# Four slots for the gates' output, and the attention's output projection in another PSUM bank

## The edit

`gates_out` and the semaphores of its stores get four slots in place of two, so ScalarE waits, before it writes a slot, for the store of the tile four before. In attention `out_ps` moves to the upper half of the bank of `PtT_ps`. With it the wait for `att_res_added` moves from the read-out to the transpose of Pt, and the projection waits for the copy `PtT_made` in place of `o_raw_made`. The third stage waits for the last `att_res_added` once more, at its second tile.

```diff
-        gates_out = sb("gates_out", [P, 2, 2, d_model])
+        gates_out = sb("gates_out", [P, 4, 2, d_model])
...
-                    sp.dma_start(gates_by_tile[t.row], gates_out[:, t.slot]).then_inc(gates_stored[t.slot], 16)
+                    sp.dma_start(gates_by_tile[t.row], gates_out[:, t.ring]).then_inc(gates_stored[t.ring], 16)
...
-                    high_low = halves_of(gates_out[:, t.slot])
+                    high_low = halves_of(gates_out[:, t.ring])
...
-                    after_dma(act, gates_stored, t, lag=2)
-                    nc.scalar.activation(gates_out[:, t.slot, 1], logsig[:, t.slot], ACT.Exp, scale=GATE)
-                    nc.scalar.activation(halves_of(gates_out[:, t.slot])[:, 0], logsig[:, t.slot], ACT.Copy
+                    after_ring_dma(act, gates_stored, t, lag=4)
+                    nc.scalar.activation(gates_out[:, t.ring, 1], logsig[:, t.slot], ACT.Exp, scale=GATE)
+                    nc.scalar.activation(halves_of(gates_out[:, t.ring])[:, 0], logsig[:, t.slot], ACT.Copy
...
                         pe.wait_ge(S["PtT_made"], tiles)
+                        pe.wait_ge(S["att_res_added"], tiles)
...
-            o_ps, out_ps = bank_o[:, 0:D], bank_o[:, D:2 * D]
-            PtT_ps = bank_PtT[:, 0:D]
+            o_ps = bank_o[:, 0:D]
+            PtT_ps, out_ps = bank_PtT[:, 0:D], bank_PtT[:, D:2 * D]
...
                     after(pe, S["o_raw_made"], t, lag=1)
-                    after(pe, S["att_res_added"], t, lag=4)
                     with_state(t, o_ps, PtT[:, t.slot], 1, S["Hv_made"], masked[:, t.slot, :, 1],
...
-                    after(pe, S["o_raw_made"], t, lag=-3)
+                    after(pe, S["PtT_made"], t, lag=-4)
                     after(pe, S["att_res_added"], t, lag=1)
                     three(out_ps, lambda p, k: oT[:, t.slot, p, k], lambda p, k: wo_hl[:, p, k],
...
                     after(pe, S["PtT_made"], t, lag=1)
+                    after(pe, S["att_res_added"], t, lag=5)
                     for a in range(PAIRS):
...
-        gates_stored = pair("gates_stored")
+        gates_stored = four("gates_stored")
```

More of the change, by code:

```diff
@@ L544, in finish_stores @@
                 def finish_stores():
+                    if in_first:
+                        for r in range(4):
+                            sp.wait_ge(gates_stored[r], 16 * tiles // 4)
                     for s in range(2):
@@ L547, in finish_stores @@
                             sp.wait_ge(qkvf_stored[s], 16 * tiles // 2)
-                            sp.wait_ge(gates_stored[s], 16 * tiles // 2)
                         sp.wait_ge(out_stored[s], 16 * (base + tiles) // 2)
@@ L944, in begin @@
                 def begin():
+                    for r in range(4):
+                        sp.wait_ge(gates_stored[r], 16 * 8)
                     for s in range(2):
                         sp.wait_ge(qkvf_stored[s], 16 * 16)
-                        sp.wait_ge(gates_stored[s], 16 * 16)
                         sp.wait_ge(out_stored[s], 16 * 16)
```

## What the kernel has to compute

```python
def _gsa_recurrence(q, k, v, s, g, scale):
    def step(carry, inp):
        hk, hv = carry
        q_t, k_t, v_t, s_t, g_t = inp
        ge = jnp.exp(g_t)
        hk = hk * ge[:, :, None, :] + k_t[..., :, None] * s_t[..., None, :]
        logits = jnp.einsum('bhk,bhkm->bhm', q_t * scale, hk)
        p = jax.nn.softmax(logits, axis=-1)
        hv = hv * ge[..., :, None] + s_t[..., :, None] * v_t[..., None, :]
        o_t = jnp.einsum('bhm,bhmv->bhv', p, hv)
        return ((hk, hv), o_t)
...
# attention, H = 4 heads of 64
q = _swish((x @ Wq).reshape(b, t, H, K))
k = _swish((x @ Wk).reshape(b, t, H, K))
v = (x @ Wv).reshape(b, t, H, V)
f = jax.nn.log_sigmoid((x @ Wf).reshape(b, t, H, M)) / GATE_LOGIT_NORMALIZER
s = 1.0 - jnp.exp(f)
o = _gsa_recurrence(q, k, v, s, f, scale=K ** (-0.5))
o = o * jax.lax.rsqrt(jnp.mean(o * o, axis=-1, keepdims=True) + NORM_EPS) * g_norm_w
return o.reshape(b, t, H * V) @ Wo
...
# feed-forward, d1 = 16 groups of 64
lr = xf @ m1
mask_logits = jnp.einsum('bl,lxy->bxy', lr, m2) + mb
quant_mask = jnp.argmax(mask_logits, axis=-1)
w = w1p[j, quant_mask]
mid = jnp.einsum('ai,aji->aj', xf, w)
relu = jax.nn.relu(mid)
v = w2p[j, quant_mask]
res = jnp.einsum('ai,aij->aj', relu, v) + b2
...
x = x + 0.5 * _L0_ffn_ref(_layernorm(x), ...)
x = x + _L0_attn_ref(_layernorm(x), ...)
x = x + 0.5 * _L0_ffn_ref(_layernorm(x), ...)
```

## The kernel as it stood

| | |
|---|---|
| median of 3 runs | 3170.24 us (3163.51 to 3170.76) |
| profiled execution | 3169.87 us, its span 3168.1 us |
| granted TensorE clock over the span | 0.989 |
| TensorE matmuls busy | 2972.7 us (94%) |
| VectorE busy | 2672.8 us (84%) |
| GpSimd busy | 1975.6 us (62%) |
| ScalarE busy | 1712.7 us (54%) |
| first stage, 100 to 1280 us, 116 tiles | TensorE 1118.05, VectorE 1018.65, ScalarE 867.77, GpSimd 905.27 us busy of 1180, clock 1.00 |
| attention, 1400 to 2350 us | TensorE 894.62, VectorE 756.10, ScalarE 516.61, GpSimd 545.50 us busy of 950, clock 0.99 |
| third stage, 2400 to 3100 us | TensorE 700.00 us busy of 700, clock 1.00 |

### Profiler output for the unedited kernel

The page is one execution under the profiler, slowest core; times in us unless marked ns, Lnnn a source line. Parts: engine busy times, 40 slices in busy tenths (PEclk is TensorE's granted clock), DMA queues, the critical chain, the costliest instruction groups (busy, mean ns, idle before and its releaser), DMA issues. The chain is left out here.

```text
span 3168.1 us, 99842 instructions
## 1 busy us (share of the span) xinstructions
PE 2972.7 (94%) x34112; PEld 2583.9 (82%) x34112; DVE 2672.8 (84%) x4369; ACT 1712.7 (54%) x4296; POOL 1975.6 (62%) x3063
## 2 busy tenths in 40 slices
PE   3999999999999999979999999999899999999999
PEld 3777777778777777758888888888788888888888
DVE  6888888888888888747787788878799999999998
ACT  2677777777777777765555555555322222222222
POOL 4677777777777777535555555555555555555553
PEclk8999999999999999989999999999899999999999
DMA  3444444444444444445566666666433333333332
GB/s 89 106 121 130 131 129 129 125 131 131 123 128 131 132 129 123 128 150 164 164 171 166 170 173 173 173 170 170 107 81 73 75 78 74 79 73 75 77 74 62
DMA packets 796453, 387.13 MB, mean 122 GB/s; under 512 B 584660, under 2 KB 730452, under 8 KB 796376
## 3 DMA queue, kind: packets, MB, share of 16 engines
q1 hardware_dynamic: 796376, 386.13, 45.9%
HBM read 184.55 MB, written 134.22 MB: 101 GB/s over the span
## 5 line engine op out<-in xcount | busy, mean ns | idle before, releaser
L757 PE MATMUL banks<-ffn_xT_hl,w_hl 128*128 128x128 f16 x12288 | 730.2, 219 | 0.0
L493 PE MATMUL banks<-w_hl,midT_hl 128*128 128x256 f16 x6144 | 714.5, 273 | 5.1 <-DVE low_hl L678 4.5
L757 PEld LDWEIGHTS banks<-ffn_xT_hl,w_hl 128*128 128x128 f16 x12288 | 704.8, 98 | 3.9 <-issue 0.5
L493 PEld LDWEIGHTS banks<-w_hl,midT_hl 128*128 128x128 f16 x6144 | 596.7, 98 | 75.4 <-DVE midT_hl L672 6.8
L651 DVE TENSOR_TENSOR_SCAN runmax<-restart,banks 128x1024 f32<-128x1024 f32 x256 | 585.5, 2287 | 8.1 <-PE banks L737 0.2
L298 POOL TENSOR_TENSOR ffn_xT_hl<-ffn_xT,ffn_xT_hl 128x256 f16<-128x256 f32 x256 | 178.0, 695 | 455.1 <-ACT ffn_xT_hl L293 455.1
L672 DVE SCALAR_TENSOR_TENSOR midT_hl<-banks,midT_hl 128x1024 f16<-128x1024 f32 x256 | 311.3, 1216 | 146.0 <-ACT midT_hl L590 143.9
L656 DVE TENSOR_TENSOR step<-runmax 128x1024 bf16<-128x1024 f32 x256 | 344.8, 1347 | 8.9
L590 ACT ACTIVATE midT_hl<-banks 128x1024 f16<-128x1024 f32 x256 | 259.6, 1014 | 148.1 <-PE banks L769 147.8
L493 PE MATMUL banks<-wqkfv_hl,att_xT_hl 128*128 128x512 f16 (+1 forms) x1536 | 293.2, 327 | 0.6 <-ACT qkvf_out L603 0.6
L1030 ACT ACTIVATE prob<-logit,minus_top 128x64 f32<-128x64 f32 x512 | 173.0, 339 | 163.0 <-DVE minus_top L1094 163.0
(11 more groups left out here) (137 smaller groups left out, 6693.6 us busy)
## 6 DMA issues: line engine op xcount, KB each, us to landing
projected<-qkvf_out SPq DMA_DIRECT2D x128, 384.0 KB, 2.4
qkv<-projected SPq DMA_DIRECT2D x128, 384.0 KB, 3.3
ffn_xT<-ffn_blocks SPq DMA_DIRECT2D x1024, 32.0 KB, 2.0
gates_d<-gates_out SPq DMA_DIRECT2D x128, 256.0 KB, 2.8
gates<-gates_d SPq DMA_DIRECT2D x128, 256.0 KB, 3.5
x_in<-in_L_attn_x SPq DMA_DIRECT2D x128, 128.0 KB, 2.6
x_res<-in_L_attn_x SPq DMA_DIRECT2D x128, 128.0 KB, 2.2
x<-x_out SPq DMA_DIRECT2D x128, 128.0 KB, 2.2
```

Of the source, the lines that this page charges most:

```text
L493: last = nc.tensor.matmul(dst, left(lp, k), right(rp, k), start=(k == 0 and lp == rp), stop=(k == blocks - 1 and lp == 1))
L757: nc.tensor.matmul(mid_ps[t.slot][:, cols], w1_hl[:, wp, k, cols], xT_hl[:, t.ring, xp, k], start=(c % PER_BANK == 0 and k == 0 and wp == xp),
```

## Expected

The prediction took a VectorE and ScalarE loop of 9.8 us per tile to bound the first stage once the store wait went. 3170 - 47 (first stage) - 10 (attention) = 3113 us, range 3091 to 3138 us.

## Timing with the edit

The edit saved 2.3% of the run time.

The changed kernel takes 3094.64 us (median of 4 runs, 3093.34 to 3099.32) against 3169.75 us before (4 runs): ratio 0.977, 95% interval 0.9753 to 0.9787, 75 us less. The profiled execution took 3093.34 us, its span is 3091.5 us, the granted clock 0.989 as before.

The account below looks back on a forecast made before the run.

Parts of the forecast that it names:

- TensorE's floor: First stage: TensorE alone, without its 61.9 us of waits, would need 9.64 us per tile, a gain of 68 us.
- 10 us for attention: Attention: the read-out's 20.5 us wait for VectorE's finishing operation shrinks by at most 14 us, part taken back: 10 us.
- The main cause: First stage: ScalarE's 269.4 us wait for the store two tiles before makes TensorE wait 61.9 us; four slots remove it.
- a loop over VectorE and ScalarE: First stage: the wait for logsig replaces the store's wait, 9.8 us per tile against 10.17 us, gaining 47 us.
- The third stage is untouched: Third stage: the change neither gains nor costs time there; no term in the sum.
- The stated way to the other side: First stage stretches to 10.17 us per tile or beyond, Pt's transpose loses the read-out's gain: about 3175 us; slower 0.02.

## Review

### Why the prediction held in direction and range, and where its steps failed

The forecast was 3113 us, with a range of 3091 to 3138 us, and the measured time is 3094.64 us: faster, as said, but by 75 us and not by 57 us. It lies near the lower end of the range. The prediction's other figures, 68 us for TensorE's floor and 10 us for attention, would have given 3092 us; that this is so near is in part luck, since the floor's gain was too small by 7 us and attention's 10 us did not come.

**The main cause: as said.** In the first stage ScalarE stood still before its gate activation at nearly every tile, 269.4 us over 116 tiles, until the store of the tile two before had landed. SyncE's queue issues that store last in its step, behind the eight moves of transposed blocks and the store of q, k and v; in the stretch around 710 us it was issued here:

```profile
706.87 0.34 SPq L535 DMA_DIRECT2D gates_d<-gates_out  x1
```

From issue to landing these stores took 2.8 us in the median (2.5 to 4.5 us), so by this estimate it landed at about 709.67 us, and the activation began at 709.68 us. So ScalarE came late to the copy that TensorE waits for, which cost TensorE 61.9 us there and 73.3 us in the whole run. With four slots TensorE's wait for that copy is 7.2 us in the whole run, and the first stage is 75.1 us shorter. With the four slots alone the kernel took 3089.4 us. With the four slots and ScalarE waiting again for the store two back it took 3167.62 us, ratio 0.9992 (0.9983 to 1.0002): the time hangs on that wait alone. Whether an earlier place in the queue would have removed the wait with two slots was not tried.

**The step that failed: what would replace the wait.** The prediction took a loop over VectorE and ScalarE as the new limit, at 9.8 us per tile. It saw a logsig end at 708.21 us and a gate activation begin at 709.68 us and put the one before the other. The stages' offsets say otherwise. In step s VectorE does the logsig of tile s-6, in the list of stages `(gate_logsig, -6)`, and ScalarE the gate activation of tile s-6, `(gate_high, -6)`, but VectorE has logsig near the head of its step and ScalarE has the gate activation at the end of its own. The logsig that ends at 708.21 us is therefore of the tile after, and the one that the activation needs was made a step earlier. In the changed kernel the activation begins at 707.53 us, before the logsig beside it at 708.19 us, without a wait. From the statistics' first and last start a tile takes 1211.3/127 = 9.54 us, and TensorE sets that. With a wait for the next tile's logsig added a tile takes 1237.2/127 = 9.74 us and the kernel 3114.27 us. So the loop was priced nearly right (9.8 us), but it isn't in the program.

**The floor was mis-sized too.** The prediction gave TensorE's floor as 9.64 us per tile and 68 us of gain, from 61.9 us of waits in 1180 us. The change won 75.1 us in that stage, of which the wait for the copy gave 66.1 us (73.3 to 7.2 us in the whole run). The rest was hidden in the busy time. From 200 to 1200 us the rows of engine totals say (busy us and count of TensorE's matmuls, then of its weight loads, then the other engines, granted clock, DMA), first before and then after:

```profile
200.00:1200.00 1000.00, 946.68 (x11178) 784.58 (x11176) 862.91 (x1278) 735.31 (x1372) 769.87 (x1176) 1.00 0.48 129
```

```profile
200.00:1200.00 1000.00, 1000.00 (x11928) 840.89 (x11926) 900.74 (x1363) 792.17 (x1465) 811.39 (x1254) 1.00 0.52 138
```

At the same clock 11178 matmuls took 946.68 us busy before, and at the pace after they need 11178/11.928 = 937.1 us. So 9.6 us per 1000 us, some 11 us in the first stage, was counted as busy though TensorE had stopped issuing; some matmuls can be missing from the counts, so this is rough. Its size fits the tail of the last matmul before each wait, about 0.16 us: a 512-column matmul is listed with 0.38 us but the next starts 0.22 us later, and the 68 waits of the whole run make 11 us. The Trainium skill, page "TensorE: Matmul & The Clock Gate", section "Step-by-step: what each phase is for", says that the draining of one matmul overlaps the filling of the next; this trace agrees, with 0.38 us against 0.22 us, as far as it goes: the ends of matmuls are modelled in the profile, their starts are not.

**Attention: a gain of 10 us was forecast, and the bank brings none to the whole.** The read-out waited 20.5 us for VectorE's finishing operation, which adds the projected output to the residual. The prediction let at most 14 us of this go, and part of that come back at the next wait for VectorE. All 20.5 us went, and the next wait, for the mask, rose only from 0.8 to 1.3 us. The transposes of Pt and the projection got no wait worth naming (0.8 us at the transposes, for GpSimd's Pt). But TensorE now arrives earlier at the transposes of k and St, and waits there for VectorE's St (7.6 to 17.4 us) and for the load of qkv (11.7 to 20.4 us): together 18.5 us more, of the 20.5 us saved. The step that failed is what was taken back, and where: not a part at the next wait for VectorE, but nearly all at the transposes, half of it for a DMA. Attention between its first and last transposes took 874.0 us in the kernel before and 876.5 us with the four slots alone, the two with the old bank, and 868.1 to 874.8 us in the five kernels that use the new one: a few us, which these single traces don't size better. With the other bank alone the whole kernel took 3170.27 us, ratio 1.000 (0.9991 to 1.0009).

**"The third stage is untouched" was wrong.** The diff has a third stage wait, and it counts. The sum bank is now one of the two banks into which the third stage's second tile makes its up products, so TensorE waits 2.2 us there for attention's last finishing operation. The 48 products behind it take 4.47 us in place of 2.84 us. The granted clock was back at 1.00 ahead of this wait and fell again behind it; the rows of engine totals of the wait, of the first 2 us of the products and of the rest (the clock stands third from the end):

```profile
2202.30:2204.40 2.10, 0.00 (x0) 0.03 (x1) 2.10 (x4) 0.41 (x2) 1.97 (x4) 1.00 0.21 31
2204.40:2206.40 2.00, 2.00 (x27) 2.00 (x28) 1.94 (x3) 0.00 (x0) 0.70 (x2) 0.72 0.44 102
2206.40:2208.70 2.30, 2.30 (x24) 2.30 (x23) 2.27 (x4) 0.42 (x1) 0.23 (x1) 0.50 0.03 4
```

The same totals over the whole turn:

```profile
2178.40:2188.40 10.00, 4.78 (x22) 2.43 (x22) 2.57 (x8) 1.15 (x4) 6.50 (x12) 0.50 0.37 75
2188.40:2198.40 10.00, 6.30 (x40) 4.50 (x41) 6.58 (x11) 1.89 (x7) 4.60 (x8) 0.50 0.46 92
2198.40:2208.40 10.00, 7.84 (x97) 7.15 (x95) 9.87 (x13) 2.29 (x5) 3.72 (x6) 0.84 0.33 84
```

A granted clock of 0.50 is the 1.2 GHz level; TensorE was busy 4.78 us and 6.30 us of 10 us there, waiting for attention's last tiles. A low clock at the turn was there before the change too, 0.65 to 0.67 over the 30 us from 2250 us on. From attention's last transposes to the last scan it took 910 us with the old bank and 914 to 915 us with the new one. With the last tile's projection alone put back in the old bank it took 911.4 us, and the kernel 3091.65 us against 3094.64 us, with ranges of the runs that touch. The Trainium skill, page "PSUM — Partial Sum Buffer", section "PSUM bank collisions raise a hardware error", says that no two of the engines may be in one bank and the same partitions at once, whatever columns they touch; that is why a move to another bank has to move waits with it. No run here took such a wait away.

**The stated way to the other side** was a first stage that stretches back to 10.17 us per tile under denser traffic, with a loss at the transpose of Pt. Neither came: 9.54 us per tile, and no wait for the finishing operation at the transposes of Pt.

Open is why the transposes of k and St wait for St and qkv as they do once TensorE is earlier; which engine's order of work sets them was not tried. Open is also whether the new bank costs the changed kernel some us: with the four slots alone the median was 3089.4 us.

### What to carry to other kernels

Where an engine off the critical path waits for its own store to land, count from the timeline how late it then comes to what the critical engine needs; a ring deep enough to take the landing off the path costs only memory, and here it was worth 2.4% of the time. Before a loop over two engines is priced from rows that stand side by side, work out from the stages' offsets which tile each row belongs to. A buffer moved to another bank takes its waits along to every user of that bank, the next stage's among them; look for the new neighbour at the turn.

### What the runs showed of the hardware

TensorE's busy time hides short stops. With the wait for the next tile's logsig the row of 200 to 1200 us reads:

```profile
200.00:1200.00 1000.00, 994.64 (x11642) 813.51 (x11641) 898.83 (x1327) 761.99 (x1430) 802.12 (x1227) 1.00 0.51 134
```

TensorE is listed busy 994.64 of 1000 us, 0.5% less than in the changed kernel, yet it did 11642 matmuls in place of 11928, 2.4% fewer, at the same clock of 1.00. The first stage was 1237.2/1211.3, or 2.1%, longer. The time in weight loads fell with the work, 840.89 to 813.51 us (3.3%). The Trainium skill, page "Perfetto Trace Analysis", section "Identifying the Most-Contended Engine", says that the busy share of matmuls is not a good measure of how close a kernel is to the roofline, since matmuls are pipelined, and to use the matmul work done in the window and the busy share of weight loads instead; these rows agree. A count of matmuls or a period per tile in the same window shows such a loss directly.
